# Causal mask of a maximum pass: added on VectorE, or accumulated on TensorE

### Which function is being tuned?

```python
xn = x * rsqrt(mean(x * x, -1) + EPS) * norm_w
q = (xn @ w_q) -> 16 heads;  k, v = (xn @ w_k), (xn @ w_v) -> 4 heads
q = q * rf;  k = k * rf
scores = einsum('brknd,bkmd->brknm', q5, k) / scale
scores = where(causal, scores, -inf)
p = softmax(scores, -1)
s = einsum('brknm,bkmd->brknd', p, v)
x = layernorm(x + (x + s @ w_o))
x_int8 = clip(round(x / x_scale), -128, 127)      # one scale for all rows
x = layernorm(x + (x_int8 @ weight_int8.T * x_scale * weight_scale.T + bias))
```

### What was edited?

Each of the 23 diagonal banks of a unit gets one more matmul, which accumulates identity times mask (both bfloat16) onto the last 128 columns of each head in the bank: 128 columns for one head, up to 512 for four. VectorE then takes one `tensor_reduce` over the whole bank; the add-and-maximum instruction per diagonal block goes. The mask value becomes -(2^127), which bfloat16 holds. The table of partial maxima has two entries a row in place of three, and GpSimd copies the mask to bfloat16 once at the start.

```diff
-NEG = -3.0e38
+NEG = -(2.0 ** 127)
...
-        maxes = sb("maxes", [P, NKV * TILES, 3])
+        maxes = sb("maxes", [P, NKV * TILES, 2])
...
-        masked = sb("masked", [P, 2, NKV, P], BF16)
+        causal_bf = sb("causal_bf", [P, P], BF16)
...
                 for n, j in enumerate(heads):
                     last = pe.matmul(ps_m[:, g, n * length:(n + 1) * length],
                                      qst[u // 2][0:KROWS, NKV * (u % 2) + j, qt * P:(qt + 1) * P],
-                                     kst[par][0:KROWS, j, k0:k0 + length], start=True, stop=True)
+                                     kst[par][0:KROWS, j, k0:k0 + length], start=n == 0, stop=not diag)
+                if diag:
+                    view = ps_m[:, g, 0:len(heads) * length].rearrange("p (j k) -> p j k", j=len(heads))
+                    last = pe.matmul(view[:, :, length - P:length], ident_bf[:, :],
+                                     causal_bf[:, :].unsqueeze(1).broadcast_to([P, len(heads), P]), start=False, stop=True)
                 last.then_inc(bank_full, 1)
...
-                free_keys = length - P if diag else length
-                if free_keys:
-                    last = dve.tensor_reduce(table[:, :, 1 if diag else 0:(1 if diag else 0) + 1], view[:, :, 0:free_keys],
-                                             AX.X, ALU.max)
-                if diag:
-                    if i >= 2 or not (isinstance(b, int) and b == 0):
-                        wait_apart(dve, bank_read, b * UNITS * NMB + i - 1)
-                    for m in range(n):
-                        last = dve.tensor_tensor_reduce(masked[:, i % 2, m], view[:, m, free_keys:length], causal[:, :], 1.0, NEG,
-                                                        ALU.add, ALU.max, table[:, m, 2:3])
+                part = 1 if diag else 0
+                last = dve.tensor_reduce(table[:, :, part:part + 1], view, AX.X, ALU.max)
                 last.then_inc(bank_read, 1)
...
+            pool.tensor_copy(causal_bf[:, :], causal[:, :])
             pool.tensor_copy(ident_bf[:, :], ident[:, :])
```

More of the change, by code:

```diff
@@ L537, in bank @@
                 u, k = divmod(i, NMB)
-                qt, heads, k0, length, _ = MAX_BANKS[k]
+                qt, heads, k0, length, diag = MAX_BANKS[k]
                 if i % NMB == 0:
```

### Where does the old version spend its time?

How to read it: one execution, slowest core, us unless ns; L and a number is a source line. 1 busy time by engine, 2 the same in 40 slices (tenths; PEclk the granted TensorE clock), 3 DMA queues, 4 the chain that set the end, 5 groups by cost and what they waited for, 6 DMA issues and landing times.

```text
span 1343.7 us, 30854 instructions
## 1 busy us (share of the span) xinstructions
PE 1165.1 (87%) x7460; PEld 506.6 (38%) x7460; DVE 1055.5 (79%) x3829; ACT 919.3 (68%) x2138; POOL 417.9 (31%) x628
## 2 busy tenths in 40 slices
PE   5599979997999798997999798997999799986552
PEld 2123424542354333542354233443454235323342
DVE  5688768886988786886988696887888698933895
ACT  4057758685778676685768566785868576874785
POOL 2012521433223411352134321352144221211774
PEclk9579989998999898998999898998999899998776
DMA  3631643015030603024210503033302521000033
GB/s 102 149 49 64 186 72 47 5 30 103 11 41 3 107 26 51 2 58 75 36 16 14 95 27 50 3 76 57 50 2 38 96 31 20 2 2 1 32 106 112
DMA packets 44306, 68.78 MB, mean 51 GB/s; under 512 B 8672, under 2 KB 25824, under 8 KB 44128
## 3 DMA queue, kind: packets, MB, share of 16 engines
q1 hardware_dynamic: 44128, 66.74, 25.6%
HBM read 41.81 MB, written 24.12 MB: 49 GB/s over the span
## 4 chain that ended last, share of the span: by engine, by line
PE 64%; DMA 11%; DVE 8%; issue 7%; ACT 4%; POOL 3%; SPq 2%; DVEq 0%; ACTq 0%; POOLq 0%
PE ps_o L587 19%; PE ps_m L555 16%; PE ps_t L569 16%; DMA qst<-scratch 7%; PE ps_j L531 4%; DVE maxes L931 3%; DMA scratch<-parts 3%; PE ps_j L503 2%; DVE masked L937 2%; PE ps_j L498 2%; ACT prob L753 2%; PE ps_j L518 2%; SPq L408 1%; PE ps_j L492 1%; PE ps_j L525 1%
## 5 line engine op out<-in xcount | busy, mean ns | idle before, releaser
L753 ACT ACTIVATE prob<-ps_t 128x512 f32<-128x512 f32 (+3 forms) x1536 | 689.3, 496 | 322.7 <-PE ps_t L569 315.5
L931 DVE TENSOR_REDUCE maxes<-ps_m 128x1 f32<-128x512 f32 (+3 forms) x1152 | 628.9, 568 | 89.7 <-PE ps_m L555 82.6
L555 PE MATMUL ps_m<-kst,qst 96*128 96x512 bf16 (+3 forms) x1536 | 463.5, 342 | 75.5 <-DMA qst<-scratch 66.7
L569 PE MATMUL ps_t<-qst,kst 99*128 99x512 bf16 (+3 forms) x1536 | 489.3, 335 | 13.7 <-issue 7.1
L1148 POOL TENSOR_SCALAR_AFFINE_SELECT prob<-prob 128x512 f32<-128x512 f32 x256 | 162.6, 635 | 662.2 <-ACT prob L753 662.2
L587 PE MATMUL ps_o<-prob,vst 128*32 128x512 f32 (+3 forms) x3072 | 336.7, 511 | 1.8 <-ACT o_sb L762 1.2
L937 DVE CUSTOM_DVE_ANT_0 masked<-ps_m,causal 128x128 bf16<-128x128 f32 x1024 | 267.4, 283 | 80.6 <-PE ps_m L555 63.7
L555 PEld LDWEIGHTS ps_m<-kst,qst 96*128 96x128 bf16 x1536 | 143.9, 100 | 342.5 <-issue 131.8
L569 PEld LDWEIGHTS ps_t<-qst,kst 99*128 99x128 bf16 x1536 | 149.6, 99 | 203.1 <-ACT prob L753 120.4
L587 PEld LDWEIGHTS ps_o<-prob,vst 128*32 128x32 f32 x3072 | 61.5, 109 | 128.2 <-issue 87.8
L937 DVE DVE_READ_ACCUMULATOR2_ANT maxes<- 128x1 f32 x1024 | 84.7, 83 | 0.4
(11 more groups left out here) (124 smaller groups left out, 895.4 us busy)
## 6 DMA issues: line engine op xcount, KB each, us to landing
qst<-scratch SPq DMA_DIRECT2D x90, 256.0 KB, 8.6
scratch<-parts SPq DMA_DIRECT2D x15, 768.0 KB, 3.4
rows<-in_L_attn_x_dram SPq DMA_DIRECT2D x8, 1024.0 KB, 8.2
kst<-scratch SPq DMA_DIRECT2D x48, 128.0 KB, 4.2
out_dram<-s_sb SPq DMA_DIRECT2D x4, 1024.0 KB, 4.4
out_dram<-resid SPq DMA_DIRECT2D x4, 1024.0 KB, 4.5
scratch<-parts SPq DMA_DIRECT2D x10, 384.0 KB, 3.6
qst<-scratch SPq DMA_DIRECT2D x12, 128.0 KB, 5.3
```

Source lines behind the costliest of these rows:

```text
L555: last = pe.matmul(ps_m[:, g, n * length:(n + 1) * length], qst[u // 2][0:KROWS, NKV * (u % 2) + j, qt * P:(qt + 1) * P], kst[par][0:KROWS ...
L569: pe.matmul(ps_t[:, i % RING, q0:CHUNK], kst[par][:, head, kt * P:(kt + 1) * P], qst[u // 2][:, NKV * (u % 2) + head, c * CHUNK + q0:(c + ...
L753: act.activation(prob[:, n % 3, head, q0:CHUNK], ps_t[:, i % RING, q0:CHUNK], ACT.Exp, scale=DH ** -0.5).then_inc(exped, 1)
L931: last = dve.tensor_reduce(table[:, :, 1 if diag else 0:(1 if diag else 0) + 1], view[:, :, 0:free_keys], AX.X, ALU.max)
```

### How long did it take before?

| what | value |
|---|---|
| median of 3 runs | 1343.14 us (1340.66 to 1344.39) |
| profiled execution | span 1343.7 us |
| TensorE (PE) busy | 1165.1 us, 87% |
| VectorE (DVE) busy | 1055.5 us, 79% |
| ScalarE (ACT) busy | 919.3 us, 68% |
| GpSimd (POOL) busy | 417.9 us, 31% |
| TensorE granted clock, 120 to 1150 us | 0.95 to 0.97 |

### What did the forecast say?

The prediction took TensorE to carry most of the chain in attention, with VectorE not the main limit: 1343 + 56 for mask matmuls - 30 for earlier bank releases = 1369 us, 2 us less for the start, so 1367 us, range 1335 to 1392.

### Faster or slower?

Change in run time: +2.3%.

The changed kernel took 1372.63 us (1371.39 to 1375.40, 4 runs) beside 1341.90 us for the kernel before: ratio 1.0229, 95% interval 1.0206 to 1.0251, so 30.7 us slower. The prediction said 1367 us (1335 to 1392).

A forecast was written before the change was run, and what follows sets the result against it.

The forecast's parts named there:

- The main cause: Attention stage: TensorE carries most of the chain that sets the end, almost 60% in the stretch read; VectorE is not the main limit.
- The step that priced the matmuls: TensorE, attention: 131,072 added mask columns at 0.22 us for 512 cost 56 us, nearly all on the path.
- nearly all on the path: TensorE, attention: the 56 us of new matmuls lengthen the kernel almost fully, as program order is fixed and the stream dense.
- a sign of such room: The forecast's own chain of waits gave 13% of a stretch of 100 us to one DMA.
- The step that priced VectorE's relief: Bank releases to TensorE: of at most 126 us of waits in 1135 us, perhaps 80 true stops, 30 us go.
- true stops: Waits for bank releases that really stop TensorE, not covered by matmuls still running: perhaps 80 of at most 126 us.
- The better guide: The two VectorE lines of the maximum pass show only some 3% of the chain in the stretch read.
- VectorE's own saving: Maximum pass on VectorE: 1024 masked maxima at 0.21 us replaced by 0.133 us more reduction each; near 70 us saved.
- The way to the other side: TensorE's gaps hold the new matmuls and 80 us of waits go against 56 us added: about 1320 us; faster, chance 0.20.

### Why was the prediction right in its total, and wrong in its terms?

The kernel went from 1341.9 to 1372.6 us, 31 us slower; the forecast was 26 us, from 56 us for the new matmuls less 30 us given back by VectorE (and 2 us at the start of the program). Measured apart, the matmuls cost 41 us and VectorE gave back 9. Both terms were too large, in opposite directions, and their errors nearly cancelled. That the total came near was luck.

**The main cause, right.** The forecast said that TensorE carries the chain and that VectorE is not the main limit. The kernel is 31 us slower because the change puts work on the engine that sets the pace of attention and takes it from one that mostly does not. With the accumulating matmuls alone (zeros in place of the mask, VectorE unchanged) the kernel took 1382.5 us beside 1341.1 us. With the shorter VectorE work alone, and no mask matmul, it took 1332.0 us. Each effect has its own run, and their product (1.021) gives the measured ratio (1.023).

**The step that priced the matmuls, mis-sized.** It said that 131,072 columns at 0.22 us for 512 cost 56 us, "nearly all on the path". The pace was right: between starts the trace has 0.06, 0.11 and 0.22 us for 128, 256 and 512 columns, 59 us in all. "Nearly all" was wrong: 41 us were paid. With a quarter of the columns the stream holds 23 us of mask matmuls and 17 us were paid; a second set of matmuls behind the first cost 39 us more. So in these runs it is a steady 0.7 or so, and no threshold. The forecast had a sign of such room at hand: its own chain of waits gave 13% of a stretch of 100 us to one DMA. Once a batch, TensorE waits for q parts that travel for some 20 us through GpSimd and two DMA transfers. Matmuls placed there before it stops shorten the stop, which is 6 to 9 us long, and the time at the 1.2 GHz level that comes with it. That is a part of the answer only. With the same VectorE work without and with the mask matmuls, the stops got 2 us shorter and work at the low clock 3 to 4 us, out of 14 us that were not paid in that stretch. The rest is many short waits, for ScalarE, GpSimd and VectorE and between instructions, that shrank a little each; what makes each shrink was not isolated. Waits for VectorE can be no large part of it: with VectorE's reductions cut to the first 128 columns of a head, the same matmuls cost 44 us.

**The step that priced VectorE's relief, mis-sized by three.** It estimated 30 us, from 126 us of weight-load idle behind VectorE, of which it took 80 us for true stops. The relief alone was worth 9 us, 2.3 of them before the interleaved stage begins, where the forecast had put 2 us. Cutting VectorE's busy time from 1055.5 to 639.6 us, far more than any mask could, gained only 26 us, 10.7 of them at that start. That leaves 15 us to be had after it, where the forecast saw 80 us of true stops. The trace of the kernel before says the same: in 1000 us it has 112 us of weight-load idle time put down to VectorE, but the matmuls behind those loads started only 11 us later than usual in all. The other nine tenths passed while earlier matmuls still ran. The freed time turned into waits of VectorE itself, 124 to 182 us in a stretch of 1000 us. The better guide stood beside it: VectorE had some 3% of the chain in the stretch that was read.

**VectorE's own saving, right.** About 70 us was forecast from 0.21 us for a masked block against 0.133 us for 128 more columns in a reduction; its busy time fell by 64 us in the changed kernel, and by 67 us with its half alone.

**The way to the other side, ruled out.** The forecast gave 0.20 to a faster kernel, 1320 us, if 80 us of waits behind VectorE went. With VectorE's reductions cut short and no mask matmul only 26 us were gained, less than the 41 us that the matmuls cost.

The Trainium skill, "Perfetto Trace Analysis", section "Identifying the Most-Contended Engine", warns that the busy share of matmuls is a poor measure of how close TensorE is to its limit. Here matmuls that take 59 us by the distances between starts raised the busy time by 45 us and moved the share from 87% to 88%, so the trace agrees.

### What carries over to other kernels?

Work moved onto the engine that carries the chain costs the larger part of the time that it takes in that engine's stream, not all of it: here 0.7, as stops and short waits of the engine shrank. Price it by the distance between starts. Relief of an engine that holds 3% of the chain in the stretch read returned little here, though 6% of its busy time went. Idle time of the weight-load queue must not be added up as stops; look at whether the matmul behind the load starts late. When two large terms of opposite sign make the forecast, test each half by itself: a good total says nothing of either.

### What did the runs show of the hardware?

- Accumulating matmuls of 32 and of 64 columns, with 128 columns of weights of their own, both took 0.03 us between starts; from 128 columns on the time followed the columns (0.06, 0.11, 0.22 us).
- A stop of TensorE of some 6 to 9 us costs more than itself: the granted clock fell to 0.50 (1.2 GHz) during it, and the first 3 to 6 us of work behind it still ran at that level.
- A weight load can be idle without holding up TensorE: of 112 us of such idle time in 1000 us only 11 us showed as later starts of the matmuls.
